# First graph layer computed as (adj h) W0 with one fp32 product, instead of adj (h W0) with products of halves

## The diff under test

The first layer is computed as (adj h) W0. `h` is scaled and split (`h_hi`, `h_lo`), multiplied by `adj` in an order that leaves the product already turned, copied to `t32` in fp32, and multiplied by W0 as it landed, fp32 by fp32. Transposes of x, W0's halves and the halves of t are gone. All of `count` now stands ahead of every other product, and `weighted` chunks are placed anew: two stand between the count and the row sums of `adj`, which stay. The first sixteen `src_r` chunks are cast by DMA in groups of 4, 4 and 8 with no wait for W0, and W0's successor in the same `raw` slot is loaded after the product with W0.

```diff
-SRC_GROUPS = [(0, 8), (8, 8), (16, 4), (20, 4), (24, 4), (28, 4)]
+SRC_GROUPS = [(0, 4), (4, 4), (8, 8), (16, 4), (20, 4), (24, 4), (28, 4)]
-LOW_BY_ACT = [0, 1, 2, 3, 8, 9, 10, 11, 12, 13]
+LOW_BY_ACT = [0, 1, 2, 3, 8, 16, 17, 18, 19]
...
@@ sync
-            sp.wait_ge(in_w0_first, 16)
-            sp.wait_ge(in_w[0], 16)
...
+            for g in range(3):
+                sp.wait_ge(srcs[g], 16)
             for s in range(1, NW):
-                if s >= RAW:
-                    sp.wait_ge(wlo_made, PIECE * (s - RAW + 1))
+                if s == RAW:
+                    sp.wait_ge(sup_done, NH)
+                elif s > RAW:
+                    sp.wait_ge(wlo_made, PIECE * (s - RAW))
@@ scalar
             for h in range(NH):
                 act.wait_ge(sscale_made, 1)
-                act.wait_ge(sup_done, h + 1)
-                nc.scalar.activation(sup_hi[:, h], sup_ps[h][:], ACT.Copy,
-                                     scale=sup_scale[:, h:h + 1]).then_inc(suphi_made, 1)
...
+                nc.scalar.activation(h_hi[:, h], u[:, h], ACT.Copy,
+                                     scale=sup_scale[:, h:h + 1]).then_inc(hhi_made, 1)
+            wdst(0, range(9, 11))
+            for i in range(2):
+                act.wait_ge(aggt_done, i + 1)
+                nc.scalar.activation(t32[:, 2 * i:2 * i + 2], t_ps[i][:].rearrange("p (c n) -> p c n", c=2),
+                                     ACT.Copy).then_inc(t0_made, 1)
+            wdst(0, range(11, 18))
@@ vector
-            t_low(0)
-            add_bias(0)
...
-            t_low(1)
-            low(0, 0)
-            low(0, 1)
...
+            def residual(h):
+                dve.wait_ge(sup_done, h + 1)
...
+            residual(0)
+            dve.wait_ge(u1_made_act, 1)
+            nc.vector.bn_stats(stats[:, 0], u[:, 0]).then_inc(stats_made, 1)
+            residual(1)
@@ tensor
-            count(0, 6)
-            pe.wait_ge(eye_made, 1)
-            turn(0, u_made, turned)
-            count(6, 6)
-            turn(1, u_made, turned)
-            count(12, 12)
+            count(0, EC).then_inc(counted, 1)
...
-            times_weight(sup_ps, 0, 0, [(0, 0)], True, False)
-            count(24, 8).then_inc(counted, 1)
-            times_weight(sup_ps, 0, 1, [(0, 0)], True, False)
...
-            pe.wait_ge(tlo_made, 2)
-            for h in range(NH):
-                times_weight(sup_ps, 0, h, [(1, 0)], False, False)
-            for h in range(NH):
-                for c in range(DC):
-                    pe.wait_ge(wlo_made, c // PC + 1)
-                    mm = nc.tensor.matmul(sup_ps[h][:], t_hi[:, c, h * P:(h + 1) * P], w_lo[0][:, c],
-                                          start=False, stop=c == DC - 1)
-                mm.then_inc(sup_done, 1)
...
+            weighted(0, 2)
...
+            weighted(2, 6)
             for q in range(NH):
-                for part, made, tile in ((0, suphi_made, sup_hi), (1, suplo_made, sup_lo)):
+                for part, made, tile in ((0, hhi_made, h_hi), (1, hlo_made, h_lo)):
                     pe.wait_ge(made, q + 1)
-                    for h in range(NH):
-                        mm = nc.tensor.matmul(agg_ps[h][:], adj[:, q, h * P:(h + 1) * P], tile[:, q],
-                                              start=part == 0 and q == 0, stop=part == 1 and q == NH - 1)
...
+                    for c in range(DC):
+                        mm = nc.tensor.matmul(t_ps[c // 2][:, (c % 2) * N:(c % 2 + 1) * N],
+                                              tile[:, q, c * P:(c + 1) * P], adj[:, q],
...
-            weighted(0, 12)
-            pe.wait_ge(tlo_made, 2)
+            weighted(8, 1)
+            for h in range(NH):
+                for c in range(DC):
+                    pe.wait_ge(t0_made, c // 2 + 1)
+                    pe.wait_ge((in_w0_first, in_w[0])[c // PC], 16)
+                    mm = nc.tensor.matmul(sup_ps[h][:], t32[:, c, h * P:(h + 1) * P], raw[:, 0, c],
+                                          start=c == 0, stop=c == DC - 1)
+                mm.then_inc(sup_done, 1)
+            weighted(9, 9)
...
             for h in range(NH):
                 turn(h, xn_made, xturned)
-            weighted(12, 2)
+            weighted(18, 2)
...
             z_first(1, z_ps[4])
-            weighted(14, 2)
+            weighted(20, 2)
...
-            weighted(16, 16)
+            weighted(22, 10)
```

More of the change, by code:

```diff
@@ L52 @@
 CAST_W = (1,)
-ROUNDED_W = [s for s in range(NW) if s not in CAST_W]
+ROUNDED_W = [s for s in range(1, NW) if s not in CAST_W]
 B_SCALE = {k: 0.5 if k == 1 else 1.0 for k in range(1, K)}
@@ L82, in build @@
         w_lo = [sb(f"w_lo{i}", [P, DC, D], F32R) for i in range(2)]
-        sup_hi = sb("sup_hi", [P, NH, D], F32R)
-        sup_lo = sb("sup_lo", [P, NH, D], F32R)
+        h_hi = sb("h_hi", [P, NH, D], F32R)
+        h_lo = sb("h_lo", [P, NH, D], F32R)
         adj = sb("adj", [P, NH, N], F32R)
@@ L136, in build @@
         b32 = [b_mem[:, k] for k in range(K - 1)] + [x_sb]
-        b_hi = [sup_hi, sb("b_hi1", [P, NH, D], F32R)]
-        b_lo = [sup_lo, sb("b_lo1", [P, NH, D], F32R)]
+        b_hi = [h_hi, sb("b_hi1", [P, NH, D], F32R)]
+        b_lo = [h_lo, sb("b_lo1", [P, NH, D], F32R)]
         xl = sb("xl", [P, NH, D], F32)
@@ L146, in build @@
         pair_a, pair_b, pair_c, pair_d = (bank[2 * i:2 * i + 2] for i in range(4))
-        count_ps, agg_ps = pair_a, pair_a
+        count_ps = pair_a
         t_ps = pair_b
@@ L172, in build @@
         srcs_used = sem("srcs_used")
-        stats_made, mv_made, u_made, ve_made, rs_made, eps1_made = (sem(n) for n in (
-            "stats_made", "mv_made", "u_made", "ve_made", "rs_made", "eps1_made"))
+        stats_made, mv_made, ve_made, rs_made, eps1_made = (sem(n) for n in (
+            "stats_made", "mv_made", "ve_made", "rs_made", "eps1_made"))
         xb_made = sem("xb_made")
@@ L179, in build @@
         whi_made, wlo_made = sem("whi_made"), sem("wlo_made")
-        turned, thi_made, tlo_made = sem("turned"), sem("thi_made"), sem("tlo_made")
+        aggt_done, t0_made = sem("aggt_done"), sem("t0_made")
         counted, adj_made, deg_done, deg_copied, dn_made, sscale_made = (sem(n) for n in (
             "counted", "adj_made", "deg_done", "deg_copied", "dn_made", "sscale_made"))
-        sup_done, suphi_made, suplo_made, agg_done, x1_made, x1b_made = (sem(n) for n in (
-            "sup_done", "suphi_made", "suplo_made", "agg_done", "x1_made", "x1b_made"))
+        sup_done, hhi_made, hlo_made, x1_made, x1b_made = (sem(n) for n in (
+            "sup_done", "hhi_made", "hlo_made", "x1_made", "x1b_made"))
         xn_made, xturned, t32_made, t32_made_dve, xhi_made, xhi_made_act, xlo_made = (sem(n) for n in (
@@ L248, in cast_high @@
                                wt[s - 1].rearrange("(c p) f -> p c f", p=P)).then_inc(w_cast[s], 16)
-            pool.wait_ge(in_w0_first, 16)
-            pool.wait_ge(in_w[0], 16)
             src_group(0)
             src_group(1)
+            src_group(2)
+            pool.wait_ge(ew_hi_made, 1)
+            nc.gpsimd.tensor_tensor(ew_lo[:], ew[:], ew_hi[:].bitcast(F32), ALU.subtract).then_inc(ew_ready, 1)
             pool.wait_ge(half_made, 1)
@@ L260, in _ @@
             nc.gpsimd.tensor_tensor(dn[:], deg0[:], half_neg[:], ALU.pow).then_inc(dn_made, 1)
+            src_group(3)
             cast_high(1)
-            src_group(2)
+            src_group(4)
             pool.wait_ge(ve_made, 2)
             nc.gpsimd.tensor_tensor(rs[:, 1], ve[:, 1], half_neg[:], ALU.pow).then_inc(rs_made, 1)
-            for g in range(3, len(SRC_GROUPS)):
+            for g in range(5, len(SRC_GROUPS)):
                 src_group(g)
@@ L274, in _ @@
         def _(act):
[L275 to L279, removed]
             def high(s):
@@ L299, in wdst @@
                 scale, made = ((ew_hi[:].bitcast(F32), wdst_hi), (ew_lo[:], wdst_lo_act))[part]
-                act.wait_ge(ew_ready, 1)
+                act.wait_ge((ew_hi_made, ew_ready)[part], 1)
                 for c in chunks:
@@ L312, in _ @@
                 act.wait_ge(mean_made, h + 1)
[L313 to L319, removed]
-            for h in range(NH):
+                nc.scalar.activation(u[:, h], x_sb[:, h], ACT.Relu, bias=x_nmean[:, h:h + 1])
                 nc.scalar.activation(scratch[:], x_sb[:, h], ACT.Square, bias=x_nmean[:, h:h + 1],
@@ L323, in _ @@
                 act.wait_ge(sq_made, h + 1)
+            act.wait_ge(in_ew, 16)
+            nc.scalar.activation(ew_hi[:], ew[:], ACT.Copy).then_inc(ew_hi_made, 1)
             wdst(0, range(4))
-            wdst(1, range(2))
+            wdst(1, range(4))
+            wdst(0, range(4, 8))
             act.wait_ge(deg_done, 1)
@@ L328, in _ @@
                                  ACT.Copy).then_inc(deg_copied, 1)
-            wdst(1, range(2, 4))
-            wdst(0, range(4, 8))
+            wdst(0, range(8, 9))
+            wdst(1, range(8, 9))
             for h in range(NH):
```

(98 more changed lines are left out.)

## What the kernel has to compute

```python
h = relu(layernorm(x))                          # x is 256 x 512, fp32
adj = zeros(256, 256).at[src, dst].set(1.0) + eye
d = rsqrt(adj.sum(axis=1, keepdims=True))
x = x + (d * adj * d.T) @ (h @ W0) + bias0      # first layer, W0 is 512 x 512

h = relu(layernorm(x))                          # second layer: its layernorm, then
xn = layernorm(h) * gamma + beta                # a Chebyshev recurrence over the graph
x = x + xn @ lin_W.T + lin_b + leaky_relu(sum_k T_k(A) xn @ cheb_W[k].T + cheb_b)
```

## Where the time went without the edit

| | |
|---|---|
| median of 3 runs | 86.47 us (86.43 to 86.53) |
| the profiled execution's own time | 86.51 us |
| its span in the profile | 84.7 us |
| TensorE busy in the span | 81.1 us (96%), 398 matmuls |
| VectorE (DVE) busy | 65.9 us (78%) |
| ScalarE (ACT) busy | 48.1 us (57%) |
| GpSimd (POOL) busy | 9.7 us (11%) |
| granted TensorE clock, as a share of full speed | 1.0 |

### Profiler output for the unedited kernel

One profiled execution on the slowest core, in us unless ns is written; L12 is line 12 of the kernel. 1 busy time (PEld: TensorE's weight loads), 2 busy tenths in 40 slices (PEclk: granted clock), 3 DMA queues, 4 the chain that ended last, 5 costly groups with the idle time before them and its releaser, 6 DMA issues.

```text
span 84.7 us, 1182 instructions
## 1 busy us (share of the span) xinstructions
PE 81.1 (96%) x398; PEld 65.3 (77%) x398; DVE 65.9 (78%) x113; ACT 48.1 (57%) x92; POOL 9.7 (11%) x20
## 2 busy tenths in 40 slices
PE   5999999999999999999999999999999999999970
PEld 3679877784887788888888888888788888888960
DVE  3799998997995899999999057690587598796670
ACT  6194999778799799999900190740545220220400
POOL 6100333440026202000000030000000000000000
PEclk9999999999999999999999999999999999999999
DMA  0885189999999972999600860003910000000033
GB/s 15 255 263 228 19 165 334 397 402 398 393 389 421 426 261 87 225 376 313 249 5 7 250 239 0 0 0 77 374 44 8 0 0 0 0 0 0 0 124 124
DMA packets 6805, 14.54 MB, mean 172 GB/s; under 512 B 784, under 2 KB 1040, under 8 KB 6800
## 3 DMA queue, kind: packets, MB, share of 16 engines
q1 hardware_dynamic: 5152, 9.23, 34.9%
q0 software_dynamic: 1648, 5.24, 17.8%
HBM read 9.75 MB, written 0.52 MB: 121 GB/s over the span
## 4 chain that ended last, share of the span: by engine, by line
PE 96%; DVE 1%; issue 0%
PE bank L708 30%; PE bank L749 17%; PE bank L827 13%; PE bank L797 11%; PE bank L660 10%; PE bank L815 3%; PE bank L672 3%; PE bank L763 3%; PE bank L678 2%; PE bank L733 2%; PE bank L724 1%; DVE res L654 1%; PE bank L837 0%; DVE warm L397 0%
## 5 line engine op out<-in xcount | busy, mean ns | idle before, releaser
L440 DVE TENSOR_TENSOR w_lo<-raw,w_hi 128x1024 fp32r<-128x1024 f32 x14 | 16.4, 1218 | 0.0
L749 PE MATMUL bank<-wdst_r,src_r 128*128 128x512 f32 x64 | 15.4, 392 | 0.0
L303 ACT ACTIVATE wdst_r<-onehot,ew_hi 128x256 fp32r<-128x256 bf16 x32 | 13.9, 500 | 0.0
L749 PEld LDWEIGHTS bank<-wdst_r,src_r 128*128 128x128 f32 x64 | 11.9, 188 | 2.5
L708 PE MATMUL bank<-w_hi,t_hi 128*128 128x512 f32 x52 | 13.5, 397 | 0.0
L708 PE MATMUL bank<-w_hi,t_lo 128*128 128x512 f32 x52 | 13.2, 394 | 0.0
L708 PEld LDWEIGHTS bank<-w_hi,t_lo 128*128 128x128 f32 x52 | 9.7, 188 | 2.2
L708 PEld LDWEIGHTS bank<-w_hi,t_hi 128*128 128x128 f32 x52 | 9.5, 188 | 2.2 <-issue 0.3
L295 ACT ACTIVATE w_hi<-raw 128x1024 fp32r<-128x1024 f32 x10 | 10.0, 1052 | 1.2 <-DMA raw<-wt 1.2
L797 PE MATMUL bank<-w_lo,t_hi 128*128 128x512 f32 x40 | 10.0, 391 | 0.0
L411 DVE TENSOR_TENSOR onehot<-iota,ed 128x512 bf16<-128x512 bf16 (+1 forms) x14 | 9.8, 762 | 0.0
(11 more groups left out here) (114 smaller groups left out, 109.9 us busy)
## 6 DMA issues: line engine op xcount, KB each, us to landing
raw<-wt SPq DMA_DIRECT2D x6, 1024.0 KB, 6.2
src_r<-onehot POOLq DMA_DIRECT2D x2, 1024.0 KB, 10.1
src_r<-onehot POOLq DMA_DIRECT2D x4, 512.0 KB, 5.2
raw<-w SPq DMA_DIRECT2D x2, 512.0 KB, 5.8
w_hi<-wt POOLq DMA_DIRECT2D x1, 1024.0 KB, 10.4
x_sb<-x SPq DMA_DIRECT2D x2, 256.0 KB, 2.9
row_bias<-rows SPq DMA_DIRECT2D x1, 512.0 KB, 12.2
row_bias<-rows SPq DMA_DIRECT2D x1, 256.0 KB, 2.7
```

Source lines behind the costliest of these rows:

```text
L303: nc.scalar.activation(wdst_r[:, c, part], onehot[:, c // QUAD, 1, c % QUAD], ACT.Copy, scale=scale[:, c:c + 1]).then_inc(made, 1)
L440: nc.vector.tensor_tensor(w_lo[slot][:, part], raw[:, s % RAW, part], w_hi[slot][:, part].bitcast(F32), ALU.subtract).then_inc(wlo_made, 1)
L749: mm = nc.tensor.matmul(aw_ps[m][:], src_r[:, c % SRC_RING, m * P:(m + 1) * P], wdst_r[:, c].rearrange("p t n -> p (t n)"), start=c == 0, ...
```

## Expected

TensorE was taken to bound the kernel: counting's end 13.3 + row sums 0.6 + adj products 1.9 + fp32 products 7.3 = 23.1 us against 21.93, so 1.2 us later, less a little for shorter gaps: 87.6 us, range 86.5 to 88.6.

## Measured

Run time went up by 12.3%.

The changed kernel takes 97.13 us (96.75 to 97.42, 4 runs) against 86.50 us in the same comparison: a ratio of 1.123, with a 95% interval of 1.119 to 1.127. It is 10.6 us slower. The span in the profile grows from 84.7 to 95.0 us, by 10.3 us. TensorE is busy for 83.9 us of it (88%), VectorE for 63.0 us, ScalarE for 46.1 us: both of the helpers have less to do than before, and TensorE has 2.8 us more.

What follows compares the result with a forecast made beforehand.

Steps and rivals of the forecast that it cites:

- Its direction: Whole kernel: predicted slower with chance 0.76, same 0.07, faster 0.17.
- its prices: First layer on TensorE: sixteen matmuls with adj at 1.9 us in all, eight fp32 products at 7.3 us.
- cover the waits: First layer: the same 64 weighted matmuls fill the waits for h's scale, the t32 copy and the second layernorm; no size.
- The relief of ScalarE and VectorE lies off the path: Helper engines: making no halves of W0 or t wins no time, since TensorE bounds the kernel; no size.
- The stretch of counting: Before the layer: counting waits for one-hot rows and ends near 13.3 us instead of 14.11, only 0.8 us won.
- The fp32 product: Product with W0: eight fp32 products of 512 columns, 0.91 us each, 7.3 us in all.
- a cost of three passes: Product with W0: an fp32 product takes 0.68 us, taking 1.8 us off, ending at 85.8 us; faster had chance 0.17.
- The products with adj: First layer: sixteen added matmuls of 256 columns, 0.11 to 0.12 us each, 1.9 us in all.

## Review

### Why the prediction was wrong

It forecast 87.6 us and a loss of about 1 us; measured were 97.13 us and a loss of 10.6 us. Its direction was right, and its prices came within 0.4 us (each group of products). One step of it, a sentence without a number, carried nearly all of the error.

- **The step that failed: the weighted chunks would "cover the waits", being the same 64 matmuls in both kernels.** Their number is the same, but which chunk stands at which place is not. The pair placed behind the second layer's first product became chunks 20 and 21, and VectorE's program makes the low part of their weighted one-hot rows only after the low halves of two weights. TensorE waited 6.35 us for it, and the granted clock fell from 1.00 to 0.50, which made the next twelve matmuls 2.0 us longer. These 8.3 us are the main cause of the measured outcome. With that one instruction of VectorE moved ahead, into a stretch in which VectorE was idle, the changed kernel took 88.31 us instead of 97.13, at full clock throughout; and the kernel before, with nothing but the low part of its two chunks in this place put behind the low halves of the same two weights, took 95.23 us (one run) instead of 86.49. The prediction followed the durations on TensorE, and for the waits it looked at VectorE's load, which does fall, and not at the order in which VectorE does its work.
- **The relief of ScalarE and VectorE lies off the path: right as to load, misleading as to order.** VectorE is busy 63.0 us instead of 65.9, and the time got worse. What an engine in order has to do in total says nothing of when it comes to the one piece that is waited for.
- **The stretch of counting: right.** Forecast was an end of counting near 13.3 us instead of 14.11; the next group started at 13.30 us. With the transposes and the first W0 products gone from between the counts of edges, TensorE waits there for one-hot rows, as forecast. Its weight loads in the changed kernel's timeline show them, for the last two groups of four chunks:

```profile
11.36 0.77 PEld L642 LDWEIGHTS bank<-onehot 128*128 128x128 bf16 x8 [0.37 <-DVE onehot L406]
12.49 0.77 PEld L642 LDWEIGHTS bank<-onehot 128*128 128x128 bf16 x8 [0.36 <-DVE onehot L406]
```

  For every four chunks there is 0.77 us of loads and 0.36 us of waiting for one-hot rows, and from 6 us on these gaps come to 2.7 us (0.84 and five of 0.36 or 0.37).
- **The fp32 product: right.** Forecast 7.3 us for eight, measured 7.12 us, so 0.89 us for one, 3.9 times the 0.228 us of an fp32r product of the same size. The 24 products of halves that it replaces took 5.77 us (0.93 + 0.93 + 2.10 + 1.81), so it is 1.35 us dearer on TensorE. The way to a faster kernel that the prediction named, a cost of three passes, did not come about. The Trainium skill, "FP8 and Floating Point Precision" (TensorE Precision Notes), says that true fp32 takes four passes through the array; the ratio of 3.9 agrees.
- **The products with adj: mis-sized by 0.4 us.** Forecast 1.9 us, measured 2.3 us, because they waited for the low half of h. ScalarE waited 2.23 us for the edge weights' low half from GpSimd, made its weighted rows late, and copied the row sums of adj only behind them, at 15.80 us. The scale of h is made from these sums. ScalarE's timeline in the changed kernel:

```profile
12.59 1.71 ACT L301 ACTIVATE wdst_r<-onehot,ew_lo 128x256 fp32r<-128x256 bf16 x4 [2.23 <-POOL ew_lo L256]
...
15.80 0.15 ACT L321 ACTIVATE deg<-bank 128x2 f32<-128x2 f32 x1
```

  With TensorE's 6.35 us wait removed and this half made on VectorE again, the products took 1.91 us and the kernel 88.03 us, where it took 88.31 with that wait alone removed.

The rest is a loss of the size that was forecast. At 88.31 us the changed kernel without the 6.35 us wait is 1.8 us over the one before, where 1.1 us was forecast, and inside the stated range. Its layer ended at 27.69 us with nine weighted chunks done, and nine take 9 x 0.457 = 4.1 us; that is 23.6 us against 21.93, so 1.65 us, where 1.2 was forecast. The sum of the work explains little of it: 7.12 + 2.33 us came, and 5.77 + 2.35 us and the first transposes went, some 1.1 us by the distance to the next group (0.68 + 0.43), a difference of 0.2 us. Of the other 1.4 us, 1.2 us is TensorE's idle time among the counts: from 3.60 to 13.30 us it is busy for all 9.70 us in the kernel before, and for 8.52 us in the changed kernel without the wait. This division is read from the traces alone; no run took it apart.

### What to carry to other kernels

When filler work is moved up or down in one engine's program, follow each piece of it to the engine that makes its input, and see where in that engine's program it stands; a total that stays the same, or a helper with less to do, is no answer. A wait on TensorE can cost more than its length, when the clock falls in it: here 6.35 us cost 8.3. Where inputs arrive piece by piece, taking away operations that ran between the pieces saves little: here 2.0 us of transposes and W0 products left the stretch of counting, and it ended 0.8 us earlier.

### What the runs showed of the hardware that was not expected

- One subtraction of 128 x 32 fp32 took 3.63 us on GpSimd while VectorE was making one-hot rows without a pause, and 0.18 us on VectorE in the kernel before. GpSimd's other small operations, of 128 x 2, took 0.72 us. GpSimd's timeline in the changed kernel:

```profile
8.93 3.63 POOL L256 TENSOR_TENSOR ew_lo<-ew,ew_hi 128x32 f32<-128x32 f32 x1
12.73 0.72 POOL L260 TENSOR_TENSOR rs<-ve,half_neg 128x2 f32<-128x2 f32 x1 [0.17 <-DVE ve L448]
```

  It ended at 12.56 us, just behind VectorE's last one-hot rows (12.44 us). The Trainium skill, "SBUF — State Buffer" (Who interferes with whom, and SBUF: two separate sides), says that GpSimd shares a pair of ports with VectorE instructions that read two inputs from SBUF, and that whichever starts first holds it for its whole instruction. The one-hot instructions do read two, and the end at that moment fits a wait for these ports. But three one-hot instructions of 1.22 us each ran in the 3.63 us, so GpSimd would have had to miss its turn between them as well, and no run here took VectorE's work away: the cause is not shown.
- How much a fallen clock costs behind a wait varies: 2.0 us behind 6.35 us of idleness in the changed kernel, about 3 us behind 5.80 us in the kernel before with the displaced instruction. The shorter wait was the dearer one.
- An fp32 product is recorded as two matmuls with a mean of 599 ns each, so the eight products stand in the trace as sixteen.
